# The experts' layer norm by batch-norm statistics, its scaling and the high part on ScalarE, and the router's products two tokens' blocks at a time

**Profile.** The page is one execution under the profiler, slowest core; times in us unless marked ns, Lnnn a source line. Parts: engine busy times, 40 slices in busy tenths (PEclk is TensorE's granted clock), DMA queues, the critical chain, the costliest instruction groups (busy, mean ns, idle before and its releaser), DMA issues.

```text
span 747.4 us, 29103 instructions
## 1 busy us (share of the span) xinstructions
PE 695.1 (93%) x9847; PEld 517.1 (69%) x9847; DVE 628.6 (84%) x2072; ACT 480.5 (64%) x1155; POOL 314.8 (42%) x627
## 2 busy tenths in 40 slices
PE   2599999999999999999997899999999999999997
PEld 2366776777767777767765677777777777777775
DVE  2568888888888888888865699999999999999987
ACT  0077778778778777777786455555565555655552
POOL 1224454454454444544565344434444344444420
PEclk9999999999999999999999799999999999999999
DMA  5312122211122211122000000000000000000001
GB/s 120 87 52 57 50 50 57 51 50 48 55 50 49 57 52 49 53 55 49 3 1 2 2 16 15 14 8 13 14 14 14 14 7 14 14 14 14 8 17 23
DMA packets 45283, 24.91 MB, mean 33 GB/s; under 512 B 23874, under 2 KB 41154, under 8 KB 45250
## 3 DMA queue, kind: packets, MB, share of 16 engines
q1 hardware_dynamic: 42914, 23.93, 13.0%
q10 hardware_dynamic: 2336, 0.54, 0.4%
HBM read 20.11 MB, written 4.36 MB: 33 GB/s over the span
## 4 chain that ended last, share of the span: by engine, by line
PE 46%; issue 29%; POOL 16%; DVE 4%; ACT 2%; POOLq 1%; SPq 1%; DMA 1%; DVEq 0%
PE psO L650 18%; PE psT L631 8%; PE psS L631 8%; POOL heads L334 5%; PE psM L513 4%; POOL attn L338 4%; POOL resid L342 3%; PE psM L662 3%; PE psM L501 2%; ACT prob L701 1%; PE psM L659 1%; DVE xn L1045 1%; POOL rstd L394 1%; POOL var L391 1%; POOL rn L377 1%
## 5 line engine op out<-in xcount | busy, mean ns | idle before, releaser
L701 ACT ACTIVATE prob<-psS,nmax 128x128 f32<-128x128 f32 x512 | 141.0, 375 | 27.6 <-DVE nmax L846 27.5
L650 PEld LDWEIGHTS psO<-w_sb,hT 128*64 128x64 f32 x4096 | 130.5, 138 | 40.4 <-issue 25.8
L650 PE MATMUL psO<-w_sb,hT 128*64 128x64 f32 x4096 | 148.0, 226 | 0.3 <-DVE prod L927 0.3
L774 ACT ACTIVATE hT<-psT,b_sb 128x512 f32<-128x512 f32 x128 | 87.2, 682 | 83.2 <-PE psT L631 83.2
L774 ACT ACTIVATE hT<-psS,b_sb 128x512 f32<-128x512 f32 x128 | 81.0, 684 | 57.9 <-PE psS L631 57.9
L846 DVE TENSOR_REDUCE nmax<-psS 128x4 f32<-128x512 f32 x128 | 86.7, 680 | 13.5 <-PE psS L467 12.4
L937 DVE TENSOR_REDUCE yout<-prod 128x64 f32<-128x576 f32 x128 | 95.7, 748 | 1.4
L709 ACT COPY probT<-psT 128x512 f32<-128x512 f32 x128 | 79.2, 620 | 26.3 <-PE psT L476 26.3
L489 PE MATMUL psO<-u,probT 128*64 128x65 f32 x2048 | 86.7, 227 | 7.0 <-ACT probT L709 5.6
L927 DVE TENSOR_TENSOR prod<-psO,wfull 128x512 f32<-128x512 f32 x128 | 87.8, 686 | 3.5 <-PE psO L650 3.5
L489 PEld LDWEIGHTS psO<-u,probT 128*64 128x64 f32 x2048 | 70.9, 138 | 26.2 <-issue 12.5
(11 more groups left out here) (132 smaller groups left out, 1313.5 us busy)
## 6 DMA issues: line engine op xcount, KB each, us to landing
pe_rows<-table SPq DMA_DIRECT2D x128, 80.0 KB, 1.9
ids<-x_ids SPq DMA_DIRECT2D x32, 256.0 KB, 3.3
out<-yout SPq DMA_DIRECT2D x32, 128.0 KB, 2.0
qkv<-w_qkv SPq DMA_DIRECT2D x2, 192.0 KB, 3.2
w_f<-w ACTq DMA_DIRECT2D x2, 128.0 KB
w_sb<-w ACTq DMA_DIRECT2D x1, 256.0 KB
table<-emb_tab SPq DMA_DIRECT2D x1, 160.0 KB, 4.2
x_int<-x_ids SPq DMA_DIRECT2D x1, 64.0 KB, 1.9
```

The source lines that it names most:

```text
L650: last = pe.matmul(Y[b % 2][t:t + 64].rearrange("p (c e) -> p e c", e=E)[:, e, :], hT[opp][:, e, place(e % 2, b) * T + t:place(e % 2, b) * ...
L701: last = act.activation(prob[q][:, 2 * p + r, :], S[r][:, (2 * q + p) * T:(2 * q + p + 1) * T], ACT.Exp, bias=nmax[r][:, q, p:p + 1])
L774: act.activation(hT[par][:, e, :], L[e % 4][:], ACT.Gelu, bias=b1_sb[:, e:e + 1]).then_inc(b_gelu, 1)
```

**Starting point.**

- time, median of 3 (lowest to highest): 749.92 us (749.09 to 752.51)
- the profiled execution: its time, its span: 749.14 us, 747.4 us
- busy over the span: TensorE, VectorE, ScalarE, GpSimd: 93%, 84%, 64%, 42%
- experts, 550 to 600 us (50 us): TensorE busy: 50.00 us
- the same: VectorE, ScalarE, GpSimd busy: 47.15, 28.84, 21.18 us
- granted TensorE clock there, as a share of full speed: 1.00
- VectorE in the experts, mean of one: hsum, nmean, vsum, var, cast to the high part: 417, 170, 405, 157, 580 ns
- xn of four sequences, of the fifth slot: 416, 255 ns
- VectorE in the attention, mean of one: bn_stats, bn_aggr (84 of each in 240 us: 12.5, 7.8 us busy): 211, 154 ns

**Reference program.**

```python
h = tok_ref(x, ...)                                    # embeddings, one graph step
h = h + attn_ref(layernorm(h), w_qkv, w_out, b_out)    # 4 heads of 64
h = h + ffn_ref(layernorm(h), gamma, beta, Wr, br, W1, b1, W2, b2)

def ffn_ref(x, ...):                                   # E = 8, H = 128
    mu = mean(x); var = mean((x - mu) ** 2)
    xn = (x - mu) * rsqrt(var + 1e-5) * gamma + beta
    logits = xn @ Wr + br
    top_vals, top_idx = top_k(logits, 2)
    w_full = softmax(top_vals) scattered to the 8 experts
    for e in range(E):
        y += (gelu(xn @ W1[e] + b1[e]) @ W2[e] + b2[e]) * w_full[..., e]
```

**Change tried.**

- The router's weight becomes a block-diagonal 128 x 16 tile, so one product covers two sequences (the turned tile holds sequence b in channels 0 to 63 and sequence b+1 in channels 64 to 127): two products a group, not four.
- The experts' layer norm takes mean and variance by `bn_stats` and `bn_aggr` on VectorE, and no longer by sums, centred rows and squares over VectorE and GpSimd. GpSimd adds 1e-5 to the variance (VectorE scaled the sum of squares and added 1e-10 before) and takes the inverse root as before; VectorE multiplies the negative mean by it (`shift`).
- The normalised rows (four sequences and a copy of the first) are written by five activations on ScalarE, after the gelu of expert 5; VectorE wrote them before.
- The high part `xhi` is written by a second activation from the turned rows on ScalarE; VectorE cast it from `xT` before. The turning of the next group and of the router's weights now wait for that.

```diff
 # GpSimd
-            def squares(k, par):
+            def add_epsilon(k, par):
...
-                pool.wait_ge(b_nmean, k + 1)
-                ge(pool, b_xn, k - 1)
-                pool.tensor_tensor(xc[par][:], resid[:, bass.ds(k * GB, GB), :],
-                                   nmean[par][:].unsqueeze(2).broadcast_to([T, GB, C]), ALU.add).then_inc(b_xc, 1)
-                ge(pool, b_vsum, k - 1)
-                pool.wait_ge(b_xc, k + 1)
-                pool.tensor_tensor(sq[par][:], xc[par][:], xc[par][:], ALU.mult).then_inc(b_sq, 1)
+                pool.wait_ge(b_moments, k + 1)
+                ge(pool, b_rstd, k - 1)
+                pool.tensor_tensor(var[par][:], moments[par][:, :, 1], eps_ln[:], ALU.add).then_inc(b_var, 1)
 # TensorE
-                for i in range(GB):
-                    last = pe.matmul(Lg[:, i * E:(i + 1) * E], xT[r][0:C, i * T:i * T + T], wr_f[:],
+                for i in range(0, GB, 2):
+                    last = pe.matmul(Lg[:, i * E:(i + 2) * E], xT[r][:, i * T:i * T + T], wr_diag[:],
                                      start=True, stop=True)
 # ScalarE
+            def normalise_rows(k, par):
+
+                act.wait_ge(b_shift, k + 1)
+                ge(act, bpe_d, k - 1)
+                for slot in range(GB + 1):
+                    b = slot % GB
+                    last = act.activation(xn[par][:, slot, :], resid[:, bass.ds(k * GB + b, 1), :].rearrange("p o c -> p (o c)"),
+                                          ACT.Identity, scale=rstd[par][:, b:b + 1], bias=shift[par][:, b:b + 1])
+                last.then_inc(b_xn, 1)
+
             def scale_x(g, r):
...
                 act.activation(xT[r][:], Dp[:], ACT.Identity, scale=gamma2[:], bias=beta2[:]).then_inc(b_xT, 1)
+                ge(act, bpe_l1, 4 * (g - 1))
+                act.activation(xhi[r][:], Dp[:], ACT.Identity, scale=gamma2[:], bias=beta2[:]).then_inc(b_xhi, 1)
...
+                    if e == 5 and live(k):
+                        normalise_rows(k, par)
                     if e == 6 and live(k - 2):
 # VectorE
-            def ln_normalise(k, par):
...
-                dve.tensor_tensor(xn[par][:, 0:GB, :], xc[par][:], rstd[par][:].unsqueeze(2).broadcast_to([T, GB, C]),
-                                  ALU.mult)
-                dve.tensor_scalar(xn[par][:, GB, :], xc[par][:, 0, :], rstd[par][:, 0:1], None, ALU.mult).then_inc(b_xn, 1)
+            def ln_shift(k, par):
+
+                ge(dve, b_xn, k - 1)
                 dve.wait_ge(b_rstd, k + 1)
...
+                dve.scalar_tensor_tensor(shift[par][:], moments[par][:, :, 0], -1.0, rstd[par][:], ALU.mult, ALU.mult) \
+                   .then_inc(b_shift, 1)
...
+            def x_low(g, r):
                 dve.wait_ge(b_xT, g + 1)
+                dve.wait_ge(b_xhi, g + 1)
...
                 if live(k - 1):
                     route_top(k - 1, opp)
                 if live(k):
-                    ln_normalise(k, par)
+                    ln_shift(k, par)
```

**After the run.** Slower: a run takes 14.2% more time than it did.

The changed kernel takes 856.96 us (856.4 to 857.46, four runs) against 750.83 us: 1.142 times as long, with a 95% interval of 1.1389 to 1.1452. The profiled execution took 857.21 us with a span of 854.9 us. Up to 380 us the two traces agree: from 300 to 340 us, for example, TensorE was busy for 38.30 us and VectorE for 33.97 us in both. The loss is in the experts, whose step grew from 10.31 us to 13.82 us; 29 full steps of 3.51 us more are 102 of the 106 us.

What follows compares the result with a forecast made beforehand. The prediction took the order on ScalarE to decide: legs of 4.0, 4.19, 1.5 and 2.2 us make a loop of about 11.9 us, 1.5 us more per step; 29 steps add 44 us, giving 794 us (8 in 10: 770 to 812).

Steps and rivals of the forecast that it cites:

- a loop through ScalarE: In each expert step, waits from third mix to next third mix close a loop of about 11.9 us, 1.5 us more.
- TensorE sets the pace before, and a shorter router would gain 0.5 us a step if loads alone decided: Expert step of 10.31 us, TensorE busy throughout; halved router products save about 0.5 of their 1.05 us.
- The forecast's other side: In the experts, shift ready when the sixth gelu ends, router's 0.5 us gained each step: 735 us; chance of faster 0.08.
- VectorE's saving: On VectorE in the experts, sums, centred rows and cast go, batch-norm instructions and shift come: net roughly 1 us a step saved.
- Third mix to bias product 4.0 us: In an expert step, TensorE's bias product starts 4.0 us after the third batch's mix, where it started after 1.91 us.
- Bias product to the scaling of the next turned rows 4.19 us: In an expert step, from TensorE's bias product to the next turned rows' scaling: 4.19 us, as in the kernel before.
- Scaling to low part 1.5 us: In an expert step, ScalarE writes x and its high part before the low part: 1.5 us.
- low part to the next third mix 2.2 us: In an expert step, low part, second mix and its sum take 2.2 us before the third mix.
- 29 steps: In the experts, 29 full steps, each 1.5 us longer, add 44 us.

**Why the prediction was wrong.**

The forecast was 794 us (770 to 812) by a loop through ScalarE; measured were 857 us. The loop was there. Its length was not 11.9 but 13.82 us, and one leg of it holds most of the difference: TensorE's stretch behind its halt, which was sized at the full clock and ran in part at half of it.

**The main cause.** The five activations that write the normalised rows stand between the sixth and the seventh gelu and wait for VectorE's shift, which comes only after the third mix. Behind them wait the seventh gelu, the copy of the turned router weights and TensorE's bias product, and the next third mix comes only after that product, the next turning and scaling, the low part and the second mix. With the same activations moved behind the eighth gelu, and nothing else changed, the kernel took 746.44 us where the changed kernel takes 856.96 us and the kernel before 750.59 us. So in this change the place cost 110 us, and all the rest of the change gains 4. With nothing but the writing of the rows moved to the same place in the kernel before, where it waits for GpSimd's inverse root, the kernel took 776.51 us: a loop too, but with halts of 0.82 to 1.10 us, the clock at 1.00, and a loss of 26 us.

**What the 110 us consist of.** Four steps measured in the traces form a ladder. In the changed kernel a step takes 13.82 us. With TensorE given idle work during its halt it takes 12.34 us (third mix at 600.59, the next at 612.93): the clock's share, 1.48 us. With only the wait left at its place and the activations moved it takes 10.70 us, at the full clock: the activations' share, 1.64 us. With the wait moved too it takes 10.13 us: the wait's share, 0.57 us. In times these are 857, 811, 763 and 746 us, so 45, 49 and 16 us; the clock's 45 us hold the two steps of 15.3 us as well, in which it stayed at half for 6.8 us. The shares hold in this order of undoing; without the activations the halt is only 0.50 us and the clock stays up by itself.

**Point by point.**

- *TensorE sets the pace before, and a shorter router would gain 0.5 us a step if loads alone decided.* The products did shrink by 0.43 us, from 1.05 to 0.62 us. But with the activations out of the way only 0.18 us of the step were gained, 10.31 to 10.13 us: TensorE then waits for GpSimd's router weights, which the longer products had hidden. The forecast's other side, 735 us, was out of reach even without the loop. VectorE's saving, put at roughly 1 us a step, was about 0.5 us: an estimate from 47.15 busy us in 50 at steps of 10.31 us and 45.70 in 50 at steps of 10.13 us. The centred rows, which the forecast took from VectorE, stood on GpSimd; the writing of the normalised rows left VectorE instead.
- *Third mix to bias product 4.0 us.* It is 4.30 us. The five activations were put at 0.22 us each, after a copy of 0.24 us; they take 1.67 us from the first to the following gelu, 0.33 us each, as neighbours overlap. The rest of that leg was put about 0.3 us too long, so two errors partly cancel.
- *Bias product to the scaling of the next turned rows 4.19 us.* This is the step that failed: 5.68 us. I took the distance over from the kernel before, in which TensorE was busy for all of 50 us, and put the clock's part at nothing without a reason. The new halt of 2.12 us changes the price of what comes after it: the granted clock falls to 0.50, and the second layer, first layer and turning in that leg take 1.49 us longer. With TensorE kept at work in the halt the leg took 4.20 us and the kernel 811.48 us, only just inside the range given. That is 1.49 of the 1.93 us by which the loop was too short.
- *Scaling to low part 1.5 us, low part to the next third mix 2.2 us.* They are 1.63 and 2.21 us.
- *29 steps.* 29 times 3.51 us is 102 us, of 106 measured. The forecast's legs add up to 11.9 us, 1.6 us a step more than before, where it counted 1.5: about 2 us too little over all steps.

Two sentences of the Trainium skill bear on the missed sizes. "ScalarE: Activation LUTs", section "What ACT_TABLE_LOAD costs", gives each activation 186 ns plus 0.833 ns an element, and about 93 ns more for every per-partition operand; with 64 elements and two such operands that is an estimate of 425 ns, and this case's trace agrees, with 428 ns for one of the rows by scale and shift, and 336 ns for one by scale alone from the centred rows (two of its operands differ: the shift is gone and the source is another tile). "TensorE: Matmul & The Clock Gate", section "Part 1: The HAM clock gate", says that a gate sets TensorE's clock by how busy the engine has lately been; this case agrees, with 0.50 for a part of each step after a halt of 2.12 us, and 1.00 from 450 to 700 us when the halt was filled.

**What to carry to other kernels.**

On an engine that runs in a fixed order, a free stretch is only usable by work whose inputs are ready there: before an instruction is moved into it, ask what it waits for, what stands behind it, and whether the answer leads back to the same wait one step later. Sum that loop, not the loads: here every engine had room, and the step was 34% longer. And where the loop makes TensorE halt, take the durations of the TensorE work behind the halt from rows at the lower clock too, as a second case; the two cases were 45 us apart.

**What the runs showed of the hardware that was not expected.**

The clock did not fall during the halt but afterwards. With TensorE still for 2.12 us in each step, the first 0.2 to 2.0 us of the work behind it were granted the full clock, and only then came more than 3 us at half of it, in a stretch in which TensorE was busy without a gap; in two steps of the changed kernel it was 6.8 us at half. Halts of 0.82 to 1.10 us in each step, in the kernel with the rows alone moved to ScalarE, left the clock at 1.00, as did halts of 0.50 us with only the wait left between the gelus. More work on TensorE, with a result that nobody reads, made the kernel 45 us faster.
